# Table lookups of a recommender tower on GpSimd: one batch of eight per chunk, or two batches of four

## What was changed

The eight lookups of a chunk are issued in two batches of four. Lookups 4 to 7 of chunk c+2 go where the eight lookups of chunk c+3 were, between the left-over parts of layers 1 and 2 of chunk c. Lookups 0 to 3 of chunk c+3 go behind the left-over parts of layer 2. Ahead of the loop, two and a half chunks are looked up instead of three. Nothing else differs.

```diff
-            for c in range(GATHER_RING - 1):
+            for c in range(2):
                 for q in range(LOOKUPS):
                     gather(c, q)
             make_rest_low(0)
-            for q in range(LOOKUPS):
-                gather(GATHER_RING - 1, q)
+            for q in range(LOOKUPS // 2):
+                gather(2, q)
             for c in range(chunks):
                 make_lows(1, c)
                 if c + 1 < chunks:
                     make_rest_low(c + 1)
-                if c + GATHER_RING < chunks:
-                    for q in range(LOOKUPS):
-                        gather(c + GATHER_RING, q)
+                if c + 2 < chunks:
+                    for q in range(LOOKUPS // 2, LOOKUPS):
+                        gather(c + 2, q)
                 make_lows(2, c)
+                if c + 3 < chunks:
+                    for q in range(LOOKUPS // 2):
+                        gather(c + 3, q)
```

## What the kernel has to compute

```python
e = stack([tbl_f[ids[:, f]] for f in range(32)], axis=1)          # (512, 32, 16)
x0 = h = e
for i in range(3):                                                # W_i: (128, 32 * rows of h)
    z = (x0[:, :, None, :] * h[:, None, :, :]).reshape(B, -1, 16)
    y = relu(einsum('oc,bce->boe', W_i, z) + b_i)
    keep, h = (y[:, :64], y[:, 64:]) if i != 2 else (y, y)
    xs.append(keep)
z = concatenate(xs, axis=1).sum(axis=2)                           # (512, 256)
t = relu(concatenate([z, dense_ctx], axis=1) @ W_top1 + b_top1)
return relu(t @ W_top2 + b_top2) @ W_top3
```

## The kernel as it stood

| | us |
|---|---|
| median of the runs | 549.97 |
| the profiled execution, its own time | 549.43 |
| its span | 547.6 |
| TensorE busy | 492.5 (90%) |
| VectorE busy | 434.3 (79%) |
| GpSimd busy | 395.8 (72%) |
| ScalarE busy | 273.8 (50%) |
| share of GpSimd's lookups in the chain that ended last | 11% |
| TensorE's matmuls waiting for GpSimd's left-over parts, in all | 16.8 |
| start of the lookups in the first turn of GpSimd's loop | 51.31 |
| their start in turn 13 | 419.05 |

### One profiled run, no edit

One profiled execution on the slowest core, in us unless ns is written; L12 is line 12 of the kernel. 1 busy time (PEld: TensorE's weight loads), 2 busy tenths in 40 slices (PEclk: granted clock), 3 DMA queues, 4 the chain that ended last, 5 costly groups with the idle time before them and its releaser, 6 DMA issues.

```text
span 547.6 us, 4765 instructions
## 1 busy us (share of the span) xinstructions
PE 492.5 (90%) x1540; PEld 294.4 (54%) x1540; DVE 434.3 (79%) x411; ACT 273.8 (50%) x338; POOL 395.8 (72%) x247
## 2 busy tenths in 40 slices
PE   0277899799989999899989998999989999999998
PEld 0034555465646565565656564655656565656463
DVE  2347869769999798969898898979896999989610
ACT  2225546345555646536554656456454556564413
POOL 6875856967788877977787868878797775655430
PEclk9989899799999999899989999999989999999799
DMA  6795979696968869695959699695959698932000
GB/s 205 184 235 153 244 200 262 169 247 137 267 153 239 178 184 227 173 228 146 242 125 249 135 226 192 179 223 160 227 138 239 129 240 189 217 65 79 1 0 0
DMA packets 28346, 96.98 MB, mean 177 GB/s; under 512 B 6433, under 2 KB 11777, under 8 KB 20130
## 3 DMA queue, kind: packets, MB, share of 16 engines
q1 hardware_dynamic: 24226, 95.63, 71.1%
q0 software_dynamic: 4096, 1.06, 1.7%
HBM read 95.09 MB, written 1.57 MB: 177 GB/s over the span
## 4 chain that ended last, share of the span: by engine, by line
PE 37%; DVE 18%; POOL 17%; issue 10%; DMA 9%; ACT 8%; SPq 2%; DVEq 0%; ACTq 0%
PE y L492 12%; POOL gathered L292 11%; PE y L482 8%; DVE z_whole L361 6%; PE y L469 6%; PE y L471 6%; DVE z_plain L361 5%; ACT z_high L565 4%; DMA xrep<-x_rows 3%; DMA x_rows<-gathered 3%; POOL rest_parts L299 3%; DVE z_low L386 3%; POOL z_low L308 3%; DVE z_psum L361 2%; ACT h L562 2%
## 5 line engine op out<-in xcount | busy, mean ns | idle before, releaser
L308 POOL TENSOR_TENSOR z_low<-z_whole,z_high 128x1024 fp32r<-128x1024 f32 x98 | 231.6, 2389 | 57.8 <-ACT z_high L565 57.6
L492 PE MATMUL y<-z_plain,w_plain 128*128 128x512 f32 x384 | 182.5, 598 | 2.8 <-DVE z_plain L361 2.8
L565 ACT ACTIVATE z_high<-z_whole 128x1024 fp32r<-128x1024 f32 x98 | 103.8, 1059 | 129.4 <-DVE z_whole L361 126.2
L469 PE MATMUL y<-z_high,w_high 128*128 128x512 f32 x320 | 157.8, 493 | 6.9 <-ACT z_high L565 6.3
L361 DVE TENSOR_TENSOR z_plain<-xrep,h 128x1024 f32<-128x1024 f32 x96 | 116.5, 1213 | 47.7 <-ACT h L562 43.8
L292 POOL DMA_INDIRECT gathered<-table,idx x128 | 123.0, 961 | 36.9 <-issue 36.6
L471 PE MATMUL y<-z_high,w_low 128*128 128x512 f32 x320 | 129.8, 405 | 0.0
L482 PE MATMUL y<-z_low,w_high 128*128 128x512 f32 x320 | 105.1, 442 | 16.8 <-POOL z_low L308 16.8
L361 DVE TENSOR_TENSOR z_whole<-xrep,h 128x1024 f32<-128x1024 f32 x98 | 118.9, 1214 | 1.3 <-POOL z_low L308 1.3
L492 PEld LDWEIGHTS y<-z_plain,w_plain 128*128 128x128 f32 x384 | 73.5, 192 | 61.8 <-issue 54.3
L469 PEld LDWEIGHTS y<-z_high,w_high 128*128 128x128 f32 x320 | 62.6, 196 | 46.7 <-ACT z_high L565 27.8
(11 more groups left out here) (30 smaller groups left out, 129.5 us busy)
## 6 DMA issues: line engine op xcount, KB each, us to landing
xrep<-x_rows SPq DMA_DIRECT2D x128, 512.0 KB, 14.0
rot<-x_rows SPq DMA_DIRECT2D x32, 512.0 KB, 5.8
rot<-x_rows SPq DMA_DIRECT2D x16, 256.0 KB, 3.1
gathered<-table,idx POOLq DMA_INDIRECT x128, 8.0
rest_rot<-x_rows SPq DMA_DIRECT2D x16, 128.0 KB, 2.2
z_whole<-w SPq DMA_DIRECT2D x2, 640.0 KB, 5.4
x_rows<-gathered SPq DMA_DIRECT2D x16, 64.0 KB, 1.5
xrep<-top SPq DMA_DIRECT2D x2, 512.0 KB, 4.6
```

The lines of the kernel that those rows point to most:

```text
L308: nc.gpsimd.tensor_tensor(out=z_low[:, no % SPLIT_RING, :, :], in0=z_whole[:, whole_no[layer, c, k] % WHOLE_RING, :, :], in1=z_high[:, no ...
L469: nc.tensor.matmul(y_of(layer, c)[:], w_high[layer][:, j, t, :], z_high[:, no % SPLIT_RING, t, :], start=False, stop=False)
L492: last = nc.tensor.matmul(y_of(layer, c)[:], w_plain[layer][:, j, t, :], z_plain[:, no % PLAIN_RING, t, :], start=k + t == 0, stop=False)
L565: return nc.scalar.activation(dst, src, ACT.Copy)
```

## Measured

Run time went up by 33.8%.

The changed kernel takes 734.94 us (median of four runs, 730.36 to 741.97) against 548.62 us for the kernel before: a ratio of 1.338, with a 95% interval of 1.326 to 1.350. It is slower by a third, with the same 4,765 instructions and the same bytes.

The account below looks back on a forecast made before the run. The prediction took a loop of lookups, store, reload and multiplies, about 44 us a chunk, to bound the kernel: 14 steps take 616 us instead of 429 us, 187 us more, giving 737 us, range 700 to 765.

Parts of the forecast that it names:

- What bounds it changes from TensorE to the loop: TensorE has work for most of the span before; afterwards lookups, row store, reload and multiplies close within one chunk, setting the period.
- Splitting the batch takes some waits off TensorE: On GpSimd, about 5 us of lookups, not 10, precede each set of left-over parts, removing some of TensorE's waits.
- the way to the other side: Reload keeps enough slack; only TensorE's 16.8 us of waits on left-over parts go: 533 us; chance 0.02 for faster by over 0.5%.
- The length of the loop, about 44 us: Lookups and landing, store to last replicated part (26.9 us), and multiply to next lookups (8.8 us): together about 44 us.
- Four lookups and their landing: GpSimd's last four lookups of a chunk, 5.0 us, plus landing of their rows, 3 to 4 us.
- From the store to the multiply on the last part of the reload: From the row store to the last replicated part, read from 251.5 to 278.4: 26.9 us.
- The third term: From VectorE's multiply reading the last replicated part, at 260.83, over the rest part to the next lookups at 269.61: 8.8 us.
- Every term of the loop adds to the time: Lookups with landing, store to last replicated part, and multiply to next lookups add up to the period, about 44 us.
- TensorE's lost time and its lower clock fall inside the wait: TensorE's lost time, also at a lower clock after idling, falls inside the loop's wait; no separate size was given.
- 14 turns: The loop binds for 14 chunks; those steps took 429 us before and take 616 us then, 187 us more.
- Before the change the loop is slack: Replicated loads end near 278.4, VectorE first needs the tile at 283.10: about 5 us of slack against some 27 us of delay.

## Afterwards

### Why the prediction was right

The main cause: the change makes the last four lookups of a chunk a whole chunk later, and SyncE's queue, which works in order, holds the replicated reload of the chunk before behind the store that waits for them. Lookups, store, reload, multiplies, rest part and the next lookups then form a loop that must be run through once per chunk. A turn takes 43.99 us against 30.51 us before, and 14 such turns make 188.7 us, and the span grew by 188.0 us. With the late lookups left alone and only the reload moved ahead of the store in the queue, the kernel took 528.4 us instead of 734.9.

- *What bounds it changes from TensorE to the loop.* Right. The reload went from 3% to 39% of the chain that ended last and TensorE from 37% to 10%. In the trace there are 3 us windows in which only DMA works.
- *Splitting the batch takes some waits off TensorE.* Right, though hidden here: the matmuls on left-over parts waited 16.8 us before and not at all after. With the same split a chunk earlier they waited 1.8 us, and the kernel took 533.5 us, 0.972 of the time before; the prediction had put a kernel that only loses these waits at 533 us, as the way to the other side.
- *The length of the loop, about 44 us.* Right in sum, with two terms off that cancel. Four lookups and their landing were put at 8 to 9 us and took 6.1 (315.74 to 321.83). The last lookup now lands some 2.4 us after it starts (from 319.50), where it took 4.8 before (246.72 to 251.54). The DMA engines were 3 to 7% busy while these lookups ran, since the reload was over, and nearly always busy up to 248 us before the change, which is the likely reason. From the store to the multiply on the last part of the reload was put at 26.9 us and took 29.7 in one turn (321.83 to 351.49). That term had been read up to the point where the DMA engines fall idle, while VectorE is released later: by the window from 348 to 351 us (share 0.29) DMA falls idle near 348.9, which is an estimate from that row, and the multiply starts at 351.49, some 2.6 us after. The Trainium skill ("DMA: Bandwidth & Descriptors", "Latency and other measured facts") states a fixed cost of about 2 us for a DMA, mostly the receipt; the trace agrees in size, and no run here takes it apart. The third term, from that multiply to the next lookups, was put at 8.8 us and took 8.8 (351.49 to 360.25).
- *Every term of the loop adds to the time.* Right, nearly in full. With two lookups in the loop instead of four the kernel took 705.3 us, 29.7 less, where 35 less were worked out; with eight it took 798.1 us, 63.2 more, where 70 more were. With 2.0 MB less of reload per chunk it took 630.3 us, and a turn got 7.6 us shorter, where 8 to 9 were worked out.
- *TensorE's lost time and its lower clock fall inside the wait.* Right. The granted clock fell to its lower level of 1.2 GHz (0.50) in each turn once TensorE had run dry, and its busy time grew from 492.5 to 546.9 us; but with 320 of its matmuls left out the kernel still took 727.1 us.
- *14 turns.* Right: 16 chunks, of which the first two have their rows ahead of the loop, and each of the 14 turns behind them takes between 42.9 and 44.7 us.

- *Before the change the loop is slack.* Right from the third turn on, where VectorE never waits for the reload, and not at the start: for the reload of chunk 1, which stands behind the store of chunk 2, VectorE waited 6.2 us. With the reload moved ahead of the store in the kernel before, that wait is gone, and the kernel took 541.65 us instead of 549.04. That the rest of this gain has the same cause is not shown.

What remains open: what makes the kernel with all eight lookups behind layer 2 lose 5%, whether VectorE held up by GpSimd, TensorE waiting for left-over parts, or both.

### What to carry to other kernels

When a load is issued later, follow it through every queue that works in order: what waits behind the wait may be a load for something else that is needed sooner. Add up the loop from that load back to itself and divide it by the chunks that it looks ahead; as long as that is below the time of a chunk, that loop costs little, and beyond it nearly every microsecond of the loop is paid in every turn. Lateness can still cost by another path: with all eight lookups behind layer 2 the sum was worked out as 29.5 us a chunk against 30.6, and the kernel took 580.7 us, 5% more than before. Measure a transfer up to where its reader is released, not up to where the DMA engines fall idle.

### What the runs showed of the hardware

VectorE instructions with both inputs in SBUF stood still while GpSimd worked on left-over parts. With all eight lookups issued behind layer 2, GpSimd reached the left-over parts of layer 1 later, and VectorE's rest product, 0.67 us alone, took 5.8 us and ended 0.5 us after GpSimd did. With that product moved out of the way, it was layer 0's two products, the next with both inputs in SBUF, which took 7.94 us instead of 2.34. Multiplies and subtractions of VectorE with one input in PSUM kept their usual 1.2 us while GpSimd worked on left-over parts, and GpSimd's own subtractions at their usual 2.4 us. The Trainium skill ("SBUF — State Buffer", "SBUF: two separate sides") states that VectorE and GpSimd share a pair of ports as an exclusive lock, and that an instruction of VectorE with two SBUF inputs contends with a GpSimd instruction that reads SBUF. The trace agrees, with one thing more: VectorE waited not for one instruction of GpSimd but for two or three that followed one another (the rest product from 277.31 to 283.11, GpSimd's three subtractions from 275.55 to 282.56). The hold-up goes the other way too: GpSimd's rest part, 1.28 us in the first turn of the kernel before, took 2.65 to 2.69 us in all later turns, beside layer 0's two products, which kept their 2.34 us. For the kernel with eight lookups behind layer 2 the hold-up made 3 to 5 us of VectorE's time in most chunks; that it accounts for all of the 5% which that kernel loses is argued from the chain and not shown, since moving the product only moved the hold-up.
